# A two-layer network on one core: the loops over the batch written out, the scan's first step and two products of the output mixture moved into the stage before, one activation-table load fewer per unit

## The chip, the cores and the metric

One core of one Trainium2 chip. The metric is the device time of one execution in microseconds (us), the median of the runs shown. The engines are named as in the profile: PE is the matmul engine, PEld its weight loads, DVE the vector engine, ACT the scalar engine, POOL the third elementwise engine, SP the engine that issues most DMAs. A name with a q behind it (PEq, SPq) is that engine's sequencer.

## The reference, cut to what matters

The input x is 4 batches of 2048 tokens of 256 floats, all in fp32. Two layers, each a sequence mixer and a feed-forward part, each with a residual sum and a normalisation behind it:

```
x = _layernorm(x + _L0_attn_ref(x, ...))   # a wave field: projections, a long convolution per head, a gate
x = _layernorm(x + _L0_ffn_ref(x, ...))    # a mixture of attention heads, below
x = _layernorm(x + _L1_attn_ref(x, ...))   # a selective state-space scan, below
x = _layernorm(x + _L1_ffn_ref(x, ...))    # 8 experts, on the first 512 tokens only

# _L0_ffn_ref: 16 experts of head size 64, weighed per token by rw
q = einsum('bte,bted->btd', rw, einsum('btc,ecd->bted', hidden_states, q_proj))   # k and v alike
attn = einsum('bqk,bkd->bqd', softmax(causal scores of q and k), v)
mixed = attn[:, :, None, :] * rw[..., None]            # the routed tiles: 16 x 64 values a token
out = einsum('bted,edc->btc', mixed, o_proj)

# _L1_attn_ref: 512 channels, 16 states
x_in, z = split(x @ W_in); x_conv = silu(conv(x_in) + conv_b)
A = -exp(A_log); Bm, Cm = split(x_conv @ W_x); dt = softplus(x_conv @ W_dt + b_dt)
h = exp(dt_t * A) * h + (dt_t * u_t) * B_t;  y_t = sum over the states of h * C_t   # over 2048 tokens
out = ((y + x_conv * D) * silu(z)) @ W_out
```

## The kernel before

The program is written engine by engine: each engine has a list of instructions in a block, engines wait for each other on semaphores, and a block ends with a barrier of all engines. Nothing is planned by a scheduler; the order on each engine is the order in the text.

**Layer 0** is a hardware loop over the 4 batches (`with nc.Fori(0, BATCH) as b`, L372). One pass holds four blocks. `wave_branch` (L409) projects the 2048 tokens in 8 units (PE at L443, ACT at L519 to L526, DVE at L556 to L579; PE may start the projections of unit u only after DVE's deposit L559 of unit u-2), while POOL adds a bias to all of `tok` in one instruction (L421) as soon as the DMA of `tok` has landed. `head_mixture` has the routed projections (L653), the causal attention (L854) and the output mixture (L980). In the attention block the 16 tiles of 128 tokens run one after another: PE forms scores, DVE takes their maximum (L922 to L929), ACT the exponential (L961), PE turns the probabilities and multiplies them with v (L909, L894), DVE divides and writes `attn` (L933 to L938, semaphore `ou`). POOL does nothing in it. In the mixture block POOL forms the routed tile `mix` of each 128 tokens (L997; two buffers), PE turns it (L1023), ACT and DVE split it into two parts (L1077, L1045), and PE multiplies it with the output weights (L1012).

At the end of each pass POOL clears the pass's semaphores between two barriers (`clear`, L61 and L62), and every engine adds to a register, compares and branches back (L372).

**Layer 1** does the projections of the first batch in a block of their own (L1131), then a hardware loop of 3 passes (`nc.Fori(0, BATCH - 1)`, L1175). A pass is one block (L1180): the scan of a batch, the output of that batch, the projections of the next. The last scan and output stand behind the loop. Each pass and the first block end in `clear` too.

`projection` has 8 units (two halves of the sequence by four groups of 128 channels, U = 8, AHEAD = 6). The input projections run 6 units ahead; then, unit by unit, PE multiplies for `dt` (L1327), DVE clips (`clip`, L1507), ACT takes Exp and Ln (`exp_ln`, L1437 and L1439), DVE finishes (`softplus`, L1514 and L1517; semaphore `du`, which frees PE's bank two units on). For units 6 and 7 of the input projections ACT has Silu of unit v-1 (L1417) and the exp_ln of unit v-6 in turn, so its function table changes to and fro. At the end, with the last units of `dt`, ACT forms the decay of the scan's first step (`first_decay`, L1450) and the first two steps' products with B (L1458), and PE turns the first of these into banks 4 to 7 (`first_to_channels`, L1375).

`selective_scan` has 64 steps (4 quarters of the sequence by 16 states). For step s, ACT makes the decay `da` (L1679, two buffers) and B times `dtu` (L1672), PE turns the latter into the channels' layout (L1605), DVE scans four groups of 128 channels (L1736, semaphore `sd`), POOL multiplies h with C in two instructions of two groups each (L1720, three buffers, semaphore `hr`), PE adds these up over the states (L1624, with L1630; semaphore `yr`). At the start of a quarter ACT copies the sums of the quarter before (`keep_y`, L1690) when its last step is added up.

The whole order of DVE in a projection's last half, which the change touches:

```
for v in range(U - AHEAD, U):
    softplus(v)
    ...
    if v + 1 < U:
        clip(v + 1)
```

Of the kernel before, what the change touches and what calls it, by code (L numbers as in the profile page):

```python
# [14 lines left out]
P = 128  # L15
# [158 lines left out]
def layer0(nc, t, out, top, tile, sem, sems, clear, release, bank, ident, ones, half_pow, layer_norm, kpad, x2_dram,  # L174
           x2T_dram):
    with ExitStack() as L:
# [10 lines left out]
        simn = tile(L, "simn", [P, KC, P])  # L187
# [5 lines left out]
        with ExitStack() as s:  # L193
# [24 lines left out]
            with nc.Block() as block:  # L218
# [22 lines left out]
                def _(pool):  # L241
                    pool.iota(ti[:, :], pattern=[[1, FIELD]], base=0, channel_multiplier=0).then_inc(iota_ready, 1)
                    pool.memset(simn[:, :, EXPERTS:P], 0.0)
# [128 lines left out]
        with nc.Fori(0, BATCH) as b:  # L372
# [245 lines left out]
def head_mixture(nc, t, b, s, tile, sem, bank, ident, half_pow, tok, xT, wmoh, wo, simn, gate_sig, causal, ident_bf,  # L618
# [4 lines left out]
    attn = tile(s, "attn", [P, TILES, EHD])  # L623
    heads = s.enter_context(ExitStack())
# [215 lines left out]
    with ExitStack() as g:  # L840
        prob = tile(g, "prob", [P, 2, SEQ])
        probT = tile(g, "probT", [P, 2, CHUNK])
        mx, den = tile(g, "mx", [P, TILES, CHUNKS]), tile(g, "den", [P, TILES, CHUNKS])
        mneg, dsum = tile(g, "mneg", [P, TILES]), tile(g, "dsum", [P, TILES])
# [9 lines left out]
        with nc.Block() as block:  # L854
            @block.sync
            def _(sp):

                sp.dma_start(xT[:, :, :], t["xT"][(b + 1) % BATCH].rearrange("(k p) n -> p k n", p=P))\
                  .then_inc(sem("next_xT"), 16)
                sp.wait_ge(sem("next_xT"), 16)  # L860

# [8 lines left out]
            def _(pe):  # L870
# [28 lines left out]
                for i in range(TILES):  # L899
                    if i + 1 < TILES:  # L900
                        scores(i + 1)
                    for n in range(first[i], first[i + 1]):
# [4 lines left out]
                        for j in range(keys // P):  # L907
                            a = c * CHUNK + j * P
                            last = pe.transpose(bank(4 + n % 2)[:, j * P:(j + 1) * P], prob[:, i % 2, a:a + P],  # L909
# [7 lines left out]
            def _(dve):  # L917
                def maximum(i):
                    for n in range(first[i], first[i + 1]):
                        _, c, keys = chunks[n]  # L920
                        dve.wait_ge(sr, n + 1)
                        dve.reduce_max(mx[:, i, c:c + 1], bank(c)[:, 0:keys], axis=AX.X)  # L922
                    dve.drain()
                    top = mx[:, i, 0:1]
                    if first[i + 1] - first[i] > 1:
                        top = mneg[:, i:i + 1]
                        dve.reduce_max(top, mx[:, i, 0:first[i + 1] - first[i]], axis=AX.X)
# [28 lines left out]
            def _(act):  # L956
                for i in range(TILES):
                    act.wait_ge(mr, i + 1)
                    for n in range(first[i], first[i + 1]):
                        _, c, keys = chunks[n]  # L960
                        act.activation(prob[:, i % 2, c * CHUNK:c * CHUNK + keys], bank(c)[:, 0:keys], ACT.Exp,  # L961
# [10 lines left out]
    with ExitStack() as g:  # L972
        x2T = tile(g, "x2T_out", [P, KC, SEQ])
        mix = tile(g, "mix", [P, 2, EXPERTS, EHD])
        mix_hi, mix_lo = (tile(g, n, [P, 2, 8, P], F32R) for n in ("mix_hi", "mix_lo"))
        mr, tr, th, tc, yr, yu = (sem(n) for n in (
            "mix_ready", "mix_tr", "mix_hi_ready", "mix_lo_ready", "o_ready", "o_used"))
        passes = [(x, part, k) for k in range(8) for x, part in ((mix_hi, 0), (mix_hi, 1), (mix_lo, 0))]
        ln2 = layer_norm("ln2", g, tok, x2T)
        with nc.Block() as block:  # L980
# [12 lines left out]
            def _(pool):  # L993
                for i in range(TILES):
                    if i >= 2:
                        pool.wait_ge(tr, 2 * i - 2)
                    pool.tensor_tensor(mix[:, i % 2, :, :],  # L997
                                       attn[:, i, :].unsqueeze(1).broadcast_to([P, EXPERTS, EHD]),
                                       rw[:, i, :].unsqueeze(2).broadcast_to([P, EXPERTS, EHD]), ALU.mult)\
                        .then_inc(mr, 1)  # L1000
# [5 lines left out]
            def _(pe):  # L1006
# [9 lines left out]
                for i in range(TILES):  # L1016
                    pe.wait_ge(mr, i + 1)
# [68 lines left out]
def layer1(nc, t, out, top, tile, sem, sems, clear, bank, ident, ones, layer_norm, x2_dram, x2T_dram, bc_dram):  # L1086
    with ExitStack() as L:
        kept = tile(L, "kept", [P, MOE_TOK // P, D])
        with ExitStack() as W:
# [12 lines left out]
            with ExitStack() as s:  # L1102
# [72 lines left out]
                with nc.Fori(0, BATCH - 1) as it:  # L1175
# [83 lines left out]
def projection(nc, tile, sem, bank, ident, xT, w_x_in, w_dt, w_x, cw, cb, bdt, a_neg, bc_dram, u, dt, dtu, b_cols,  # L1259
# [20 lines left out]
    class Steps:  # L1280
# [212 lines left out]
        def vector(dve):  # L1493
# [40 lines left out]
            for v in range(U - AHEAD, U):  # L1534
# [4 lines left out]
                if v + 1 < U:  # L1539
                    clip(v + 1)  # L1540
# [627 lines left out]
```

## Time and profile before

| what | value |
|---|---|
| median of 3 runs | 3732.65 us (3730.20 to 3733.83) |
| the profiled execution, its own time | 3733.13 us |
| its span, first to last instruction | 3731.3 us, so 1.8 us lie around it |
| mean granted clock of PE | 0.962 of full speed |
| busy: PE, DVE, ACT, POOL | 3299.7, 2690.4, 2018.3, 1546.2 us |
| layer 0, four passes | first matmul of a pass at 35.45, 448.09, 861.37, 1273.89 us |
| layer 1, first scan of a batch on DVE | at 1805.08, 2285.31, a third pass, and 3238.84 us |

A timeline row reads: start in us, length in us, engine, line, operation, out<-in, shapes, how many instructions are merged, and in brackets the engine's idle time before it with what ended it. "issue" in brackets means that the profile shows nothing the engine waited for. PE's clock is granted at one of two levels, 1.2 and 2.4 GHz; a share of 0.76 is a mixture of both.

### The profile page before, as it was taken

The numbers are of one execution on the slowest core, as the hardware profiler recorded it, in microseconds if no ns is written. First come the engines' busy times: TensorE is split into PE (matmuls) and PEld (weight loads), VectorE is DVE, ScalarE is ACT, GpSimd is POOL, SyncE is SP. The second block draws the span as 40 slices with busy tenths as digits, with TensorE's granted clock in tenths as the row PEclk, the third lists the DMA queues.
The fourth block names the chain that finished last, engine by engine and source line by source line (L and its number), as shares of the span: only waits on it lengthen the run. The fifth ranks groups of instructions, "written<-read, shape, count | busy, mean of one in ns | idle before, by whom it ended". The sixth has DMA issues, their size and how long they took to land. (4 is left out here: it accounts for less than half of the span.)

```text
span 3731.3 us, 53569 instructions
## 1 busy us (share of the span) xinstructions
PE 3299.7 (88%) x19676; PEld 2562.2 (69%) x19676; DVE 2690.4 (72%) x4602; ACT 2018.3 (54%) x3256; POOL 1546.2 (41%) x765
## 2 busy tenths in 40 slices
PE   6898889998999889998888998888988889888877
PEld 2687758794778658783687745877558875488756
DVE  5676567654775567654899767997669985699948
ACT  4224232333224332324899547997379982799812
POOL 1100410031101310030699604997039980299915
PEclk9998999999999999998999999999999999999989
DMA  4000100001000200002111210112101122011230
GB/s 151 1 1 24 69 1 1 23 20 50 1 3 22 69 1 1 23 35 67 35 56 57 80 39 28 56 57 82 44 20 57 56 67 67 13 57 56 72 96 7
DMA packets 103563, 155.30 MB, mean 42 GB/s; under 512 B 15832, under 2 KB 54624, under 8 KB 101744
## 3 DMA queue, kind: packets, MB, share of 16 engines
q1 hardware_dynamic: 101552, 151.60, 12.6%
q8 instruction: 166, 2.72, 0.3%
q14 instruction: 117, 0.96, 0.1%
q10 hardware_dynamic: 1728, 0.02, 0.0%
HBM read 124.81 MB, written 26.78 MB: 41 GB/s over the span
## 5 line engine op out<-in xcount | busy, mean ns | idle before, releaser
L1720 POOL TENSOR_TENSOR hc<-h,c_sb 128x1024 f32<-128x1024 f32 x344 | 811.4, 2384 | 457.5 <-DVE h L1736 449.9
L1736 DVE TENSOR_TENSOR_SCAN h<-da,state,PS 128x512 f32<-128x512 f32 x768 | 902.2, 1257 | 18.7 <-PE PS L1605 13.5
L1605 PE MATMUL PS<-ident,tok 128*128 128x128 f32 x4032 | 598.6, 280 | 145.6 <-DVE h L1736 96.8
L1605 PEld LDWEIGHTS PS<-ident,tok 128*128 128x128 f32 x4032 | 453.5, 142 | 231.0 <-DVE h L1736 171.1
L1679 ACT ACTIVATE da<-dt,a_neg 128x2048 f32<-128x2048 f32 x252 | 505.9, 2008 | 20.7 <-issue 10.4
L1672 ACT ACTIVATE tok<-dtu,b_cols 128x512 f32<-128x512 f32 x768 | 492.4, 725 | 0.0
L1720 POOL TENSOR_TENSOR kept<-h,c_sb 128x1024 f32<-128x1024 f32 x168 | 400.9, 2386 | 3.3 <-PE PS L1630 3.3
L779 DVE SCALAR_TENSOR_TENSOR acc<-PS,rw,acc 128x192 f32<-128x192 f32 x768 | 283.6, 413 | 139.6 <-PE PS L697 75.9
L1624 PE MATMUL PS<-ident,hc 128*128 128x128 f32 x2752 | 357.3, 273 | 10.9 <-ACT dtu L1690 7.3
L122 POOL TENSOR_TENSOR ln_rstd<-ln_var,eps_pow 128x4 f32<-128x4 f32 x50 | 55.2, 1104 | 655.4 <-DVE ln_var L115 432.2
L1624 PEld LDWEIGHTS PS<-ident,hc 128*128 128x128 f32 x2752 | 310.1, 141 | 18.7 <-ACT dtu L1690 9.2
L997 POOL TENSOR_TENSOR mix<-attn,rw 128x1024 f32<-128x1024 f32 x64 | 121.4, 1905 | 442.3 <-POOLq L854 390.1
L1736 DVE TENSOR_TENSOR_SCAN h<-da,PS 128x512 f32<-128x512 f32 x256 | 285.2, 1195 | 9.9 <-issue 8.1
L697 PE MATMUL PS<-wmoh_hi,xhi 128*128 128x512 f32 x768 | 252.2, 410 | 12.6 <-POOL xlo L661 12.6
L443 PE MATMUL PS<-xT,wqkvg 128*128 128x512 f32 x512 | 230.9, 613 | 34.0 <-issue 17.9
L697 PE MATMUL PS<-wmoh_lo,xhi 128*128 128x512 f32 x768 | 247.1, 403 | 0.0
L697 PE MATMUL PS<-wmoh_hi,xlo 128*128 128x512 f32 x768 | 245.7, 401 | 0.0
L1327 PE MATMUL PS<-u,w_dt 128*128 128x512 f32 x512 | 229.6, 605 | 15.4 <-DVE dt L1514 15.4
L661 POOL TENSOR_TENSOR xlo<-xT,xhi 128x256 fp32r<-128x256 f32 x64 | 47.3, 742 | 464.5 <-ACT xhi L803 464.5
L443 PEld LDWEIGHTS PS<-xT,wqkvg 128*128 128x128 f32 x512 | 100.1, 197 | 162.8 <-issue 156.6
L1327 PEld LDWEIGHTS PS<-u,w_dt 128*128 128x128 f32 x512 | 97.8, 193 | 140.6 <-issue 121.9
L1624 PE MATMUL PS<-ident,kept 128*128 128x128 f32 x1344 | 175.1, 273 | 6.6 <-ACT shared L1690 5.1
(277 smaller groups left out, 6144.6 us busy)
## 6 DMA issues: line engine op xcount, KB each, us to landing
c_sb<-bc_rows SPq DMA_DIRECT2D x256, 256.0 KB, 3.1
xT<-in_xT SPq DMA_DIRECT2D x5, 2048.0 KB, 7.6
tok<-in_x SPq DMA_DIRECT2D x4, 2048.0 KB, 9.5
x_after_layer<-tok SPq DMA_DIRECT2D x16, 512.0 KB, 2.9
xT_after_layer<-x2T_out SPq DMA_DIRECT2D x16, 512.0 KB, 2.7
tok<-x_after_layer SPq DMA_DIRECT2D x16, 512.0 KB, 5.4
out<-tok SPq DMA_DIRECT2D x16, 512.0 KB, 3.0
x2T<-xT_after_layer SPq DMA_DIRECT2D x12, 512.0 KB, 3.9
```

The costliest lines, as they stand in the source:

```text
L122: pool.tensor_tensor(rstd[:, w], var[:, w], eps_pow[:, w], ALU.pow).then_inc(rstd_ready, 1)
L443: last = pe.matmul(bank(4 * (u % 2) + kind), wqkvg[:, k, m * P:(m + 1) * P], xT[:, k, n * CHUNK:(n + 1) * CHUNK], start=(k == 0), stop=(k ...
L697: last = pe.matmul(bank(j), x[:, i % 2, k, :], wmoh[part][:, k, j * CHUNK:(j + 1) * CHUNK], start=(q == 0), stop=(q == len(passes) - 1))
L779: op = dve.scalar_tensor_tensor(acc[:, i % 2, e % 4, :], expert(e), rw[:, i, e:e + 1], acc[:, i % 2, e % 4, :], ALU.mult, ALU.add)
L997: pool.tensor_tensor(mix[:, i % 2, :, :], attn[:, i, :].unsqueeze(1).broadcast_to([P, EXPERTS, EHD]), rw[:, i, :].unsqueeze(2).broadcast_t ...
L1327: last = pe.matmul(bank(where + j)[0:rows, :], weights(k), u[:, k, n * CHUNK:(n + 1) * CHUNK], start=(k == 0), stop=(k == KI - 1))
L1605: op = pe.transpose(fill_bank(x)[:, c * P:(c + 1) * P], bt_at[s_ % 2][:, c, m * P:(m + 1) * P], ident[:, :])
L1624: op = pe.matmul(bank(Y + c)[:, m * P:(m + 1) * P], hc_at[(2 * s_ + j) % 3][:, i, c * P:(c + 1) * P], ident[:, :], start=(n == 0 and m == ...
L1672: act.activation(bt_at[s_ % 2][:, c, :], turned(q)[:, c, :], ACT.Copy, scale=b_cols[:, 4 * q + c, n:n + 1]).then_inc(pd, 1)
L1679: act.activation(da[:, s_ % 2, :, :], dt[:, :, span(q)], ACT.Exp, scale=a_neg[:, n:n + 1]).then_inc(dr, 1)
L1720: pool.tensor_tensor(hc_at[p % 3], h[:, s_ % 2, 2 * j:2 * j + 2, :], c_sb[:, s_ % 3, :].unsqueeze(1).broadcast_to([P, 2, CHUNK]), ALU.mult)\
L1736: dve.tensor_tensor_scan(h[:, s_ % 2, m, :], da[:, s_ % 2, m, :], fill_bank(("b", s_, m)), first, ALU.mult, ALU.add).then_inc(sd, 1)
```

## The change

Both loops become Python loops, so the passes stand in the program one behind another; addresses that came from a register become constants. `mix` moves from the mixture block to the whole of `head_mixture`, and POOL forms its first two tiles in the attention block, each after `attn` of its tile is written. The probabilities of even tiles get a smaller buffer, `mx` two slots, `mneg` and `dsum` the buffers `ss` and `rs`, and `simn` loses its padding with the memset of it. In `projection`, ACT loads the table that has both Exp and Ln ahead of `exp_ln` in the loop over units 6 and 7; DVE does the scan of step 0 after `softplus(6)` and ahead of `clip(7)`; ACT forms the decay of step 1 as well, after the second products with B. In `selective_scan` step 0's scan and step 1's decay are gone, and all counts of `sd` and `dr` are one step lower.

```diff
-        with nc.Fori(0, BATCH) as b:
+        for b in range(BATCH):
...
+    def spread(pool, i):
+        pool.tensor_tensor(mix[:, i % 2, :, :],
+                           attn[:, i, :].unsqueeze(1).broadcast_to([P, EXPERTS, EHD]),
+                           rw[:, i, :].unsqueeze(2).broadcast_to([P, EXPERTS, EHD]), ALU.mult).then_inc(mixed, 1)
...
+            @block.gpsimd
+            def _(pool):
+                for i in range(2):
+                    pool.wait_ge(ou, i + 1)
+                    spread(pool, i)
...
                 for i in range(TILES):
                     if i >= 2:
                         pool.wait_ge(tr, 2 * i - 2)
-                    pool.tensor_tensor(mix[:, i % 2, :, :],
...
+                        spread(pool, i)
...
-                with nc.Fori(0, BATCH - 1) as it:
+                for it in range(BATCH - 1):
...
+            def first_decay(n):
+                act.activation(da[:, n, :, :], dt[:, :, 0:CHUNK], ACT.Exp, scale=a_neg[:, n:n + 1]).then_inc(hd, 1)
...
                 silu(v - 1)
+                act.preload_act_table_set("natural_log_exp_and_others")
                 exp_ln(v - AHEAD)
...
-            first_decay()
+            first_decays()
             first_times_b(0)
             exp_ln(KI + 2)
             first_times_b(1)
+            first_decay(1)
             exp_ln(KI + 3)
...
+            def first_scan():
+                dve.wait_ge(hd, 1)
+                dve.wait_ge(hb, 1)
+                for m in range(KI):
+                    dve.tensor_tensor_scan(h[:, 0, m, :], da[:, 0, m, :], bank(4 + m), 0.0, ALU.mult, ALU.add)
...
+                if v == U - 2:
+                    first_scan()
                 if v + 1 < U:
                     clip(v + 1)
...
                 if kind == "b":
-                    pe.wait_ge(sd, KI * i + j + 1)
+                    if i:
+                        pe.wait_ge(sd, KI * (i - 1) + j + 1)
...
-                if s_ + 1 < S:
+                if 2 <= s_ + 1 < S:
                     decay(s_ + 1)
...
-                    pool.wait_ge(sd, KI * s_ + 2 * j + 2)
+                    if s_:
+                        pool.wait_ge(sd, KI * (s_ - 1) + 2 * j + 2)
...
-            for s_, (q, n) in enumerate(steps):
+            for s_, (q, n) in list(enumerate(steps))[1:]:
```

## Rows read from the trace of the kernel before

**Rows 1.** One line's instructions, layer 0's loop edge: duration in ns, min/median/max.

```profile
L372 PEldq COMPARE_BRANCH  x4: 79/3454/3895, 444.5 to 1683.3; - x4
```

**Rows 2.** Waits: engine, line, releaser; us in total, times, longest.

```profile
PE PS L443 <- issue: 17.9, 3, 6.3
...
PE PS L443 <- DVE dep L559: 3.1, 3, 1.2
```

**Rows 3.** Timeline, from layer 0's first pass into its second.

```profile
443.01 0.37 SPq L989 DMA_DIRECT2D xT_after_layer<-x2T_out  x1
...
448.09 16.38 PE L443 MATMUL PS<-xT,wqkvg 128*128 128x512 f32 x32 [5.87 <-issue]
...
455.35 8.85 POOL L421 TENSOR_TENSOR tok<-tok,bout 128x4096 f32<-128x4096 f32 x1 [7.80 <-DMA tok<-in_x]
455.59 9.17 DVE L556 SCALAR_TENSOR_TENSOR qf<-feat_tmp 128x512 f32<-128x512 f32 x1 [15.39 <-ACT feat_tmp L520]
```

**Rows 4.** Timeline of PE, first pass of layer 0.

```profile
35.45 57.44 PE L443 MATMUL PS<-xT,wqkvg 128*128 128x512 f32 x128 [12.96 <-PEq L218]
```

**Rows 5.** Timeline, attention block into mixture block, first pass.

```profile
367.81 5.62 POOL L997 TENSOR_TENSOR mix<-attn,rw 128x1024 f32<-128x1024 f32 x3 [98.15 <-POOLq L854]
369.76 1.09 PE L1023 MATMUL PS<-ident,mix 128*128 128x128 f32 x8 [2.58 <-POOL mix L997]
...
371.08 1.29 DVE L1045 TENSOR_TENSOR mix_lo<-PS,mix_hi 128x512 fp32r<-128x512 f32 x2 [3.58 <-ACT mix_hi L1077]
371.62 1.97 PE L1023 MATMUL PS<-ident,mix 128*128 128x128 f32 x8 [0.77 <-POOL mix L997]
...
373.24 0.56 PE L1012 MATMUL PS<-wo_hi,mix_hi 128*128 128x256 f32 x1
```

**Rows 6.** Timeline of DVE, start of the attention block, first pass.

```profile
297.15 0.28 DVE L938 TENSOR_SCALAR attn<-PS,dsum 128x64 f32<-128x64 f32 x1
...
299.70 0.15 DVE L929 TENSOR_SCALAR mneg<-mx 128x1 f32<-128x1 f32 x1
```

**Rows 7.** Timeline, the second projections of layer 1, table loads.

```profile
2230.19 1.28 ACT L1439 ACT_TABLE_LOAD   x1
...
2233.91 1.37 PE L1327 MATMUL PS<-u,w_dt 128*128 128x512 f32 x2 [3.87 <-DVE dt L1514]
```

**Rows 8.** Timeline, end of those projections into the second scan.

```profile
2274.99 1.28 DVE L1507 TENSOR_SCALAR dtu<-PS,bdt 128x1024 f32<-128x1024 f32 x1 [3.76 <-PE PS L1327]
2276.31 1.06 ACT L1437 ACTIVATE dtu<-dtu 128x1024 f32<-128x1024 f32 x1 [5.26 <-DVE dtu L1507]
...
2279.86 1.23 DVE L1517 TENSOR_TENSOR dtu<-dt,u 128x1024 f32<-128x1024 f32 x1
...
2285.31 3.44 DVE L1736 TENSOR_TENSOR_SCAN h<-da,PS 128x512 f32<-128x512 f32 x3 [4.22 <-issue]
...
2287.72 2.36 POOL L1720 TENSOR_TENSOR hc<-h,c_sb 128x1024 f32<-128x1024 f32 x1 [111.44 <-DVE h L1736]
```

**Rows 9.** Timeline, out of layer 1's loop into the last scan.

```profile
3236.59 1.23 DVE L1517 TENSOR_TENSOR dtu<-dt,u 128x1024 f32<-128x1024 f32 x1
3238.78 2.00 ACT L1679 ACTIVATE da<-dt,a_neg 128x2048 f32<-128x2048 f32 x1 [2.07 <-PEq L62]
...
3241.25 2.37 POOL L1720 TENSOR_TENSOR hc<-h,c_sb 128x1024 f32<-128x1024 f32 x1 [106.55 <-DVE h L1736]
```

**Rows 10.** Timeline, first block of layer 1 into the first scan.

```profile
1803.47 0.87 DVE L1172 TENSOR_SCALAR skip<-ident,dskip 128x128 f32<-128x128 f32 x4
...
1807.49 2.37 POOL L1720 TENSOR_TENSOR hc<-h,c_sb 128x1024 f32<-128x1024 f32 x1 [122.48 <-DVE h L1736]
```

**Rows 11.** Stretches of the second scan: length; PE, PEld, DVE, ACT, POOL busy; PEclk; DMA.

```profile
2286.00:2300.00 14.00, 12.91 (x79) 10.22 (x80) 14.00 (x14) 13.77 (x19) 12.28 (x6) 0.76 0.14 40
2300.00:2590.00 290.00, 253.82 (x2121) 230.89 (x2120) 282.11 (x243) 275.62 (x366) 286.58 (x124) 1.00 0.20 61
```

**Rows 12.** Timeline of the second scan, end of its first quarter.

```profile
2363.83 2.07 ACT L1690 ACTIVATE shared<-PS 128x512 f32<-128x512 f32 x4 [0.76 <-PE PS L1630]
```

More of the change, by code:

```diff
@@ L186, in layer0 @@
         cct = tile(L, "cct", [P, KC, D])
-        simn = tile(L, "simn", [P, KC, P])
+        simn = tile(L, "simn", [P, KC, EXPERTS])
         gate_sig = tile(L, "gate_sig", [P, EXPERTS])
@@ L623, in head_mixture @@
     attn = tile(s, "attn", [P, TILES, EHD])
+    mix = tile(s, "mix", [P, 2, EXPERTS, EHD])
+    mixed = sem("mix_ready")
+    def spread(pool, i):
+        pool.tensor_tensor(mix[:, i % 2, :, :],
+                           attn[:, i, :].unsqueeze(1).broadcast_to([P, EXPERTS, EHD]),
+                           rw[:, i, :].unsqueeze(2).broadcast_to([P, EXPERTS, EHD]), ALU.mult).then_inc(mixed, 1)
     heads = s.enter_context(ExitStack())
@@ L840, in head_mixture @@
     with ExitStack() as g:
-        prob = tile(g, "prob", [P, 2, SEQ])
+        prob_even, prob_odd = tile(g, "prob_even", [P, SEQ - P]), tile(g, "prob_odd", [P, SEQ])
+        prob = [prob_even, prob_odd]
         probT = tile(g, "probT", [P, 2, CHUNK])
-        mx, den = tile(g, "mx", [P, TILES, CHUNKS]), tile(g, "den", [P, TILES, CHUNKS])
-        mneg, dsum = tile(g, "mneg", [P, TILES]), tile(g, "dsum", [P, TILES])
+        mx, den = tile(g, "mx", [P, 2, CHUNKS]), tile(g, "den", [P, TILES, CHUNKS])
+        mneg, dsum = ss, rs
         scale = 1.0 / math.sqrt(EHD)
@@ L908, in _ @@
                             a = c * CHUNK + j * P
-                            last = pe.transpose(bank(4 + n % 2)[:, j * P:(j + 1) * P], prob[:, i % 2, a:a + P],
+                            last = pe.transpose(bank(4 + n % 2)[:, j * P:(j + 1) * P], prob[i % 2][:, a:a + P],
                                                 ident[:, :])
@@ L921, in maximum @@
                         dve.wait_ge(sr, n + 1)
-                        dve.reduce_max(mx[:, i, c:c + 1], bank(c)[:, 0:keys], axis=AX.X)
+                        dve.reduce_max(mx[:, i % 2, c:c + 1], bank(c)[:, 0:keys], axis=AX.X)
                     dve.drain()
-                    top = mx[:, i, 0:1]
+                    top = mx[:, i % 2, 0:1]
                     if first[i + 1] - first[i] > 1:
                         top = mneg[:, i:i + 1]
-                        dve.reduce_max(top, mx[:, i, 0:first[i + 1] - first[i]], axis=AX.X)
+                        dve.reduce_max(top, mx[:, i % 2, 0:first[i + 1] - first[i]], axis=AX.X)
                         dve.drain()
@@ L960, in _ @@
                         _, c, keys = chunks[n]
-                        act.activation(prob[:, i % 2, c * CHUNK:c * CHUNK + keys], bank(c)[:, 0:keys], ACT.Exp,
+                        act.activation(prob[i % 2][:, c * CHUNK:c * CHUNK + keys], bank(c)[:, 0:keys], ACT.Exp,
                                        bias=mneg[:, i:i + 1], scale=scale, accum_out=den[:, i, c:c + 1])\
@@ L973, in head_mixture @@
         x2T = tile(g, "x2T_out", [P, KC, SEQ])
-        mix = tile(g, "mix", [P, 2, EXPERTS, EHD])
         mix_hi, mix_lo = (tile(g, n, [P, 2, 8, P], F32R) for n in ("mix_hi", "mix_lo"))
-        mr, tr, th, tc, yr, yu = (sem(n) for n in (
-            "mix_ready", "mix_tr", "mix_hi_ready", "mix_lo_ready", "o_ready", "o_used"))
+        tr, th, tc, yr, yu = (sem(n) for n in (
+            "mix_tr", "mix_hi_ready", "mix_lo_ready", "o_ready", "o_used"))
         passes = [(x, part, k) for k in range(8) for x, part in ((mix_hi, 0), (mix_hi, 1), (mix_lo, 0))]
@@ L1016, in _ @@
                 for i in range(TILES):
-                    pe.wait_ge(mr, i + 1)
+                    pe.wait_ge(mixed, i + 1)
                     if i >= 2:
@@ L1449, in first_decay @@
                     act.wait_ge(first.a_neg, 1)
-                act.activation(da[:, 0, :, :], dt[:, :, 0:CHUNK], ACT.Exp, scale=a_neg[:, 0:1])
+                first_decay(0)
+            def first_decay(n):
+                act.activation(da[:, n, :, :], dt[:, :, 0:CHUNK], ACT.Exp, scale=a_neg[:, n:n + 1]).then_inc(hd, 1)
             def first_times_b(n):
@@ L1676, in decay @@
                 q, n = steps[s_]
-                if s_ >= 2:
-                    act.wait_ge(sd, KI * (s_ - 1))
+                if s_ >= 3:
+                    act.wait_ge(sd, KI * (s_ - 2))
                 act.activation(da[:, s_ % 2, :, :], dt[:, :, span(q)], ACT.Exp, scale=a_neg[:, n:n + 1]).then_inc(dr, 1)
```

18 lines of the change are left out of this document (8 added, 10 removed).

## The prediction

> **What bounds the kernel now.** The chain that ended last reaches back only through the experts, so I read the kernel stage by stage: first the stretches (who is busy in each), then the timeline at each edge that the change touches (who starts last there, and what let it go), then the waits (how often the same idle piece returns).
>
> Layer 0 is PE's: its projections run without a gap in the first pass [rows 4], and in a pass the idle pieces are at block edges. The reader is to see three of them. At the loop's back edge PE's branch takes 3.5 us in the median, though the exit of the same loop takes 79 ns [rows 1]; PE then starts for no reason that the profile shows ("issue") 5.87 us after its last work, 17.9 us in three passes [rows 2, 3]. A little later DVE stands in one instruction of 9.17 us while POOL adds the bias [rows 3], and PE waits for its result, 3.1 us in three passes [rows 2]. And in front of the output mixture PE waits 2.58 us for POOL's first product, then 0.77 us for the second [rows 5].
>
> In layer 1's scan four engines are close to full: DVE 282, POOL 287, ACT 276 and PE 254 of 290 us [rows 11]. The one that starts last is POOL: its first product begins at 2287.72, behind two DVE scans that begin at 2285.31 [rows 8]. At the first quarter's end ACT copies the sums and has waited 0.76 us for PE's last addition [rows 12], which follows POOL's product; so the quarter is as long as POOL's products, and a scan ends earlier by what POOL starts earlier.
>
> In the projections of layer 1 PE waits 3.87 us for DVE, which waits for ACT's Ln behind a table load of 1.28 us [rows 7]. From there to the end PE has little idle time, so this wait lies on the path.
>
> **The change part by part.** The sum is made against the profiled execution's 3733.1 us, 0.5 us over the median shown.
>
> *Layer 0's loop.* Three back edges go. What stays is the barrier. Its price I take from layer 1's loop exit, where no branch back is taken: DVE ends at 3236.59 + 1.23 = 3237.82 and ACT's first instruction, which waits for nothing else, starts at 3238.78, 0.96 us later [rows 9]. In layer 0 the last to arrive is SP, at 443.01 + 0.37; so PE would start at 444.34 instead of 448.09, 3.75 us earlier [rows 3]. The three idle pieces are 17.9 us, a mean of 5.97 where this one is 5.87, so three edges give 3 x 3.75 + 0.3 = 11.5 us. DVE's collision with POOL stays, since the DMA of `tok` and so the 8.85 us instruction come no earlier; but PE is then 3.75 us further on, much as in the first pass, where it runs through 57.44 us without a wait [rows 4]. DVE would have written its first deposit ahead of the collision; POOL's instruction ends 455.35 + 8.85 - 444.34 = 19.9 us after PE's start, the second deposit follows within 2 to 3 us, and PE needs it after three units of 57.44 / 8 = 7.2 us, at 21.6 or later. I count the 3.1 us of waits as gained [rows 2]. Together 14.6 us; bounds 11.5, if the wait only moves, and 15.8, if each pass gets the first one's pace.
>
> *Two products in the attention block.* Each takes 5.62 / 3 = 1.9 us on POOL [rows 5], which does nothing in that block. PE then turns the first tile 0.1 us behind the barrier, at 367.8 instead of 369.76, and the second right behind it. ACT and DVE have the first tile ready 371.08 + 1.29 - 369.76 = 2.6 us after that, at 370.4; PE begins to multiply then and not at 373.24: 2.8 us [rows 5]. The second tile's turn took 1.97 us against the first one's 1.09 for the same work, a spell at the lower clock behind the wait; without that wait up to 0.5 us more. I take 3.1 us, four times 12.4; bounds 2.0 (the first wait alone) and 3.35 (both).
> What can these products cost? The first may run as soon as `attn` is written, at 297.43, so to about 299.4; DVE's next instruction with input and output in SBUF is at 299.70 [rows 6], so I take nothing. If they did meet, DVE would stand up to 1.9 us a product, 15.2 us in all. That such a meeting stalls DVE shows in the 9.17 us [rows 3].
> The Trainium skill says in "GPSIMD Engine Reference", Key points, that GpSimd shares its SBUF interfaces with VectorE, and contends with instructions that have two SBUF inputs or run in a two-port mode. DVE's 9.17 us agree; whether L929 is in such a mode no row shows, and by the rule its worst is the 15.2 us just named.
>
> *Table loads.* Before exp_ln of units 6 and 7 two loads become one. For the second of these the load that goes stands directly ahead of the Ln that DVE and then PE wait for: 1.28 us earlier [rows 7]. The other one is covered, since ACT next waits for PE's projection. Four projections: 5.1 us; bounds 0 (loads remain) and 5.1.
> The Trainium skill gives about 2.7 us for a table load ("ScalarE: Activation LUTs", Table sets: the hidden batching unit); by that the four would give 10.8 us and the sum would end 5.7 us lower. The measured 1.28 us decides.
>
> *Step 0's scan and step 1's decay in the projections' tail.* DVE is idle for 3.76 us ahead of clip(7) [rows 8], waiting for PE. Three scans take 3.44 us, spaced by 1.1, so four take 4.6 [rows 8]; with a wait or two clip(7) comes 0.9 us late, and behind it the last Exp, Ln and DVE's two instructions, which set the block's end: -0.9 us, four times -3.6. Bounds: nothing, and 4 x 4.6 = 18 if that idle time were gone. Step 1's decay is 2.0 us on ACT [rows 9], in front of which 5.26 us are idle [rows 8]: nothing. Behind ACT only Exp is queued, which waits for DVE anyway.
>
> *The scan's start.* POOL needs neither a DVE scan nor a branch any more. DVE ends at 2281.09; 0.9 us of barrier later POOL can start, at 2282.0 instead of 2287.72: 5.7 us, at two edges 11.5 [rows 8]. At the last scan, where there was no branch back, it is 3241.25 - 3237.82 - 0.9 = 2.5 [rows 9], at the first 1807.49 - 1804.34 - 0.9 = 2.3 [rows 10]. Together 16.3 (bounds: 7, two branches of 3.5 alone [rows 1], and 17). Will the others follow? POOL's third product needs step 1's scan, 4.7 us on; PE turns four tiles for it with no wait, DVE needs 4.6 us from the first. ACT has one decay fewer. Yes, if PE's clock allows it.
>
> The memset, smaller buffers and constant addresses cost nothing and give nothing: POOL's and SP's first work in a block waits for a DMA, as the bias does [rows 3].
>
> Sum: 14.6 + 12.4 + 5.1 - 3.6 + 16.3 = 44.8; 3733.1 - 44.8 = 3688.
>
> **The rivals.**
> *The pause moves along.* If straight code paused at each pass's start as the branch does, layer 0 would give nothing and the two inner scan edges 3.5 us less: 14.6 + 7 = 21.6 less, 3710. For it: the pause is of unknown cause in the profile. Against: the first pass, which no branch precedes, starts without one and runs as fast.
> *PE is too slow at the scan's start.* The granted clock is 0.76 in the first 14 us of the scan [rows 11], so 0.24 x 14 x 2 = 6.7 us at the lower level. If PE then held POOL's third and fourth products by 2.5 us a scan, 10 us go: 3698. Against: PE starts 4 to 5 us earlier too, and its clock with it.
> *POOL and DVE meet in the attention block*: 15.2 us, 3703. The gap to L929 is only 0.3 us, but a short overlap costs only its length.
> *The table set doesn't take*, and the loads stay: 5.1 us, 3693. Against: the same call ahead of the later units is followed by no load.
> *Slower:* PE stays at the lower clock in the scan. At full clock PE is busy 253.82 of 290 us [rows 11], so at half clock the same work takes 507.6: each us of scan at half clock loses 1 - 290 / 507.6 = 0.43 us. The gain of 45 us is used up by 105 us of it, 26 a scan on top of the 7 now. For it: the change gives PE more work right behind an idle barrier. Against: that stretch ends at full clock within 14 us in the trace.
>
> **How the numbers follow.** The forecast 0.75, its own range 3681 to 3694 by the bounds of its terms; the pause 0.08 (3710), the clock at the scan's start 0.06 (3698), the meeting 0.05 (3703), the loads 0.03 (3693), slower 0.03. The range 3680 to 3704 holds all but the first and last of these. Runs of this kernel lie within 0.1% of each other, so 0.2% or 7.5 us is about what can be told from no change: all cases but the last are faster by more. Faster 0.95, same 0.02, slower 0.03.
>
> **What would show it.** Right: no idle piece ahead of L443 but about 2 us, and no wait there for L559 in passes 2 to 4; PE's wait for `mix` gone; one load for each exp_ln of the first two units and 2.6 us instead of 3.87 ahead of the fourth `dt` product; clip(7) under a us late; POOL's first product 0.9 us behind DVE's last instruction of the projections, and POOL's products back to back from there to the first quarter's end. Wrong, if POOL shows new idle pieces in the first steps of a scan, if DVE has long instructions in the attention block, or if an idle piece of 3 us returns inside the straight code.

## The result and the profile after

The changed kernel takes 3666.28 us (median; 3664.82 to 3668.62) against 3732.93 before: a ratio of 0.9823, 95% interval 0.9806 to 0.984. That is 66.6 us less, where the forecast was 44.8 less and its range ended at 3680. Its profiled execution took 3667.67 us, with a span of 3665.9 (before 3731.3) and a mean granted clock of 0.967 (before 0.962).

All the marks that the prediction named for its own steps are there. At layer 0's edge, timeline of the changed kernel:

```profile
435.24 0.36 SPq L1002 DMA_DIRECT2D xT_after_layer<-x2T_out  x1
...
436.62 8.81 PE L442 MATMUL PS<-xT,wqkvg 128*128 128x512 f32 x14 [2.04 <-PEq L62]
...
445.91 8.89 POOL L420 TENSOR_TENSOR tok<-tok,bout 128x4096 f32<-128x4096 f32 x1 [6.08 <-DMA tok<-in_x]
445.94 9.21 DVE L544 COPY conv<-dep 128x128 f32<-128x128 f32 x3
```

PE starts 1.02 us behind SP's last issue, where it took 4.71 [rows 3]. DVE still stands for 8.9 us beside POOL's bias, now in one copy (the longest of the three in the row); but among the waits of PE the one for `dep` [rows 2] is gone. From the attention block into the mixture, and POOL's product in all passes (one line's instructions; ns, min/median/max):

```profile
363.08 0.28 DVE L952 TENSOR_SCALAR attn<-PS,rs 128x64 f32<-128x64 f32 x1 [0.95 <-PE PS L908]
363.69 1.94 PE L1033 MATMUL PS<-ident,mix 128*128 128x128 f32 x16 [0.65 <-PEq L862]
...
364.83 3.77 POOL L627 TENSOR_TENSOR mix<-attn,rw 128x1024 f32<-128x1024 f32 x2 [64.90 <-PE PS L1033]
...
366.32 0.39 PE L1022 MATMUL PS<-wo_hi,mix_hi 128*128 128x256 f32 x1 [0.70 <-DVE mix_lo L1055]
```

```profile
L627 POOL TENSOR_TENSOR mix<-attn,rw x64: 1896/1906/1909, 294.8 to 1623.7; 128x1024 f32<-128x1024 f32 x64
```

Both tiles are turned in 1.94 us, and PE no longer waits for `mix` (2.58 and 0.77 us before [rows 5]). In the attention block DVE's small instructions keep their 0.15 and 0.28 us in all 64 tiles, so no meeting of POOL and DVE shows there. Ahead of the `dt` products, and from the last of them into the second scan:

```profile
2182.61 1.28 ACT L1487 ACT_TABLE_LOAD   x1
...
2183.91 1.06 ACT L1448 ACTIVATE dtu<-dtu 128x1024 f32<-128x1024 f32 x1
2184.99 1.06 ACT L1450 ACTIVATE dtu<-dtu 128x1024 f32<-128x1024 f32 x1
...
2187.42 2.84 PE L1338 MATMUL PS<-u,w_dt 128*128 128x512 f32 x6 [2.58 <-DVE dt L1530]
...
2222.97 4.55 DVE L1539 TENSOR_TENSOR_SCAN h<-da,PS 128x512 f32<-128x512 f32 x4
2227.43 1.26 DVE L1523 TENSOR_SCALAR dtu<-PS,bdt 128x1024 f32<-128x1024 f32 x1
...
2232.28 1.23 DVE L1533 TENSOR_TENSOR dtu<-dt,u 128x1024 f32<-128x1024 f32 x1
...
2234.34 4.70 POOL L1747 TENSOR_TENSOR hc<-h,c_sb 128x1024 f32<-128x1024 f32 x2 [101.58 <-POOLq L62]
```

One load stands ahead of Exp (L1448), none ahead of Ln (L1450), and PE waits 2.58 us where it waited 3.87 [rows 7]. The first scan runs in DVE's idle time, clip(7) has lost its 3.76 us of idle time [rows 8] and starts 0.66 us behind the last `dt` product, where it started 0.04 us behind it. POOL starts 0.83 us behind DVE's last instruction and then has no idle piece up to the first quarter's end. From its first product to its last the second scan takes 301.6 us for 301.5 before. Its first 14 us and the 290 behind them (columns as in [rows 11]; the granted clock is the third number from the end):

```profile
2232.60:2246.60 14.00, 10.58 (x76) 9.66 (x77) 12.02 (x11) 12.27 (x18) 12.26 (x6) 0.88 0.13 44
2246.60:2536.60 290.00, 253.32 (x2124) 231.32 (x2123) 281.62 (x243) 275.91 (x366) 286.44 (x124) 1.00 0.19 60
```

So where do 20 us more come from? I took every stage from its first row to its last in both timelines and subtracted, all passes together:

```
stage                                         forecast  measured (us gained)
loop edges of layer 0 (3)                        11.5      12.5
wave part to the first routed product (4)         3.1       3.3
routed projections (4)                            0        11.7
attention (4)                                     0        -3.1
mixture (4)                                      12.4      13.8
dt projections (4)                                5.1      10.2
last dt product to POOL's first product (4)      12.7      14.0
rest                                              0         3.0
sum                                              44.8      65.4
```

The routed projections run from their first product to their last, the attention from there to the last `attn`. Four terms hold to 1.4 us or better. Three rows have no term in the forecast, and one is twice its size. Of the rest, 1.7 us lie in the input projections of layer 1's second batch. The missing term of the routed projections shows best. ACT rounds one input tile for each routed tile, so the time from its first to its last instruction, over their count less one, is the pace of a tile. The line of `xhi`, steady part of the second pass, first before, then after:

```profile
L803 ACT ACTIVATE xhi<-xT x12: 417/418/420, 587.3 to 682.1; 128x256 fp32r<-128x256 f32 x12
```

```profile
L810 ACT ACTIVATE xhi<-xT x11: 417/417/418, 581.9 to 666.6; 128x256 fp32r<-128x256 f32 x11
```

94.8 / 11 = 8.62 us became 84.7 / 10 = 8.47 us, for the same 36 matmuls, in which PE is back to back at a granted clock of 1.00 in both kernels: from start to start they take mostly 231 and 236 ns before, 226, 229 and 232 after. Times 16 tiles and four passes this is 9.6 us. The attention block, which the forecast took to stay as long, got longer in passes 2 to 4; its first 20 us in passes 2 and 3 (length, PE busy, PEclk, DMA), before and after:

```profile
703.50:723.50 20.00, 14.49 (x78) 0.69 0.29 106
1117.00:1137.00 20.00, 14.98 (x82) 0.71 0.29 106
```

```profile
687.50:707.50 20.00, 15.57 (x69) 0.57 0.28 106
1090.60:1110.60 20.00, 16.07 (x74) 0.58 0.29 106
```

PE is busy for longer and does less: 0.57 means 17 of the 20 us at the lower clock of 1.2 GHz, 0.69 means 12. POOL's two products are not the reason: in products_alone (below), which has them too, the four attention blocks are together 0.8 us shorter than before.

### The profile page after: what moved, and what is told of

Read it like the earlier page. It is cut to its first block and busy times, and to the rows that moved or that the text cites. A ratio compares the mean times of both kernels' runs of the same rounds, so it can differ in the third digit from the quotient of the medians.

```text
span 3665.9 us, 53312 instructions
## 1 busy us (share of the span) xinstructions
PE 3273.9 (89%) x19676; PEld 2563.4 (70%) x19676; DVE 2691.8 (73%) x4602; ACT 2001.0 (55%) x3245; POOL 1545.6 (42%) x764
## 5 line engine op out<-in xcount | busy, mean ns | idle before, releaser
L1763 DVE TENSOR_TENSOR_SCAN h<-da,state,PS 128x512 f32<-128x512 f32 x768 | 902.2, 1256 | 17.6 <-PE PS L1630 12.4
L1630 PE MATMUL PS<-ident,tok 128*128 128x128 f32 x4032 | 591.1, 280 | 142.2 <-DVE h L1763 70.1
L1704 ACT ACTIVATE da<-dt,a_neg 128x2048 f32<-128x2048 f32 x248 | 497.8, 2007 | 5.0 <-DVE h L1763 4.6
L1763 DVE TENSOR_TENSOR_SCAN h<-da,PS 128x512 f32<-128x512 f32 x240 | 269.1, 1197 | 10.7 <-PE PS L1630 10.7
L1338 PE MATMUL PS<-u,w_dt 128*128 128x512 f32 x512 | 224.5, 594 | 10.3 <-DVE dt L1530 10.3
```

The source lines that it names most:

```text
L1338: last = pe.matmul(bank(where + j)[0:rows, :], weights(k), u[:, k, n * CHUNK:(n + 1) * CHUNK], start=(k == 0), stop=(k == KI - 1))
L1630: op = pe.transpose(fill_bank(x)[:, c * P:(c + 1) * P], bt_at[s_ % 2][:, c, m * P:(m + 1) * P], ident[:, :])
L1704: act.activation(da[:, s_ % 2, :, :], dt[:, :, span(q)], ACT.Exp, scale=a_neg[:, n:n + 1]).then_inc(dr, 1)
L1763: dve.tensor_tensor_scan(h[:, s_ % 2, m, :], da[:, s_ % 2, m, :], fill_bank(("b", s_, m)), first, ALU.mult, ALU.add).then_inc(sd, 1)
```

## The experiments

Fifteen kernels. My theories: the change moved two tiles in SBUF, and PE's pace hangs on their address; and idle time of PE costs twice, once as idle time, and again as a stretch at the lower clock behind it. The rivals: the pace belongs to the straight instruction stream, and the second 1.69 us of a `dt` wait to the table load itself. The ratios are to the kernel before, run again beside each group of kernels; its median lay between 3730.9 and 3732.9 us, so a difference between kernels of two groups is known to some 2 us.

### One part of the change alone

loops_alone writes out both loops of the kernel before, and nothing else:

```
-        with nc.Fori(0, BATCH) as b:
+        for b in range(BATCH):
...
-                with nc.Fori(0, BATCH - 1) as it:
+                for it in range(BATCH - 1):
```

> The kernel before with nothing but its two loops written out. Edges: 12.5 us in layer 0 (3.9 to 4.5 at each of three passes) and about 3 from the wave part, where the gate features and the first table product no longer start together; some 1.7 in the projections into layer 1. If the faster routed projections of the changed kernel (8.47 us a tile where 8.62 stood, about 2.1 a pass) come from the addresses of their tiles, which here stay, the tiles keep 8.62 and the whole gains 15 to 18 us (3715 to 3718). If they come from the instruction stream that has no loop any more, the tiles fall to 8.47 and the whole gains 24 to 29 us (3704 to 3709).

3705.37 us, ratio 0.993 (0.9913 to 0.9946). The tile stays at 8.62 us, so the pace is not the instruction stream's. The total lies in the rival's range all the same. For the most part that is because I had left out layer 1: the stages gain 12.45 us at layer 0's edges and 3.37 and 3.02 at the two inner scan starts, 19 of the 22.6 us by which its profiled span is shorter. The profiled execution (3710.53 us, mean clock 0.962) was the longest of four, though; the others took 3704 to 3706 at 0.966. So some 8 of the median's 27 us are not placed; the clock points to less time at the lower level, but no trace of those executions shows where.

products_alone moves the two products (`mix` allocated ahead of the attention's tiles, `spread` called on POOL in the attention block, and the smaller `simn`, `prob`, `mx` and shared buffers that make room), with both loops kept.

> The kernel before with nothing but the two first products formed in the attention block, and with the tiles' places in SBUF that this needs. The mixture gains 3.1 to 3.5 us a pass (12.4 to 14 in all). If the routed projections' pace hangs on where their tiles lie, it falls from 8.62 to 8.47 us a tile here and gives 8 to 12 us more: 3707 to 3713. If it belongs to the written-out loops, the tiles stay at 8.62 and the time is 3718 to 3722.

3707.93 us, 0.9938 (0.9921 to 0.9954), as my theory had it. The mixture gains 14.1 us, the routed projections 9.9, with tiles of 8.47 us.

table_alone adds one line ahead of `exp_ln(v - AHEAD)`:

```
+                act.preload_act_table_set("natural_log_exp_and_others")
```

> The kernel before with nothing but the added table preload, so that Exp and Ln of one unit share a table. If only the loads count (1.28 us each, four of them on the path), it gains 5.1 us: 3727 to 3728. If the longer wait before each of these dt projections also brought TensorE's lower clock for 3.4 us behind it (1.7 us each, at three of the four), the shorter wait leaves it at the full clock and the gain is 10.2 us: 3722 to 3723.

3721.04 us, 0.9971 (0.9961 to 0.9982), 1 us under the range of the second case: the dt projections gain 2.98, 2.98, 2.98 and 1.28 us, 10.2, the changed kernel's own figures. Seven us of PE from the end of the wait (length, PE busy, PEclk, DMA), before and in table_alone:

```profile
2233.90:2240.90 7.00, 6.99 (x13) 0.76 0.01 2
```

```profile
2226.70:2233.70 7.00, 6.94 (x16) 1.00 0.01 2
```

A clock of 0.76 is 0.24 x 7 x 2 = 3.4 us at the lower level, in which PE does half, so 1.7 us late. Behind the shorter wait it stays at the full clock.

scan_alone moves the first scan (`first_scan`, `first_decay(1)`, and the scan's counts that follow from it), with loops and loads kept.

> The kernel before with nothing but the scan's first step moved into the projections' tail (with the second decay). If the four scan starts are what they were worked out to be, less 0.9 us of tail each, it gains 12.7 us: 3719 to 3721. If a shorter pause of TensorE at the scan's start also takes away part of the stretch at the lower clock there (10.2 us of it before, 3.4 after), a start gains up to 3.4 us more where the next step hangs on TensorE, and the whole is 3707 to 3716. If the step only moves along and POOL's first product starts where it started, nothing: 3732.

3724.15 us, 0.9978 (0.9969 to 0.9988), in none of the ranges. The starts gain 1.84, 4.85, 4.53 and 1.86 us, but in the second and third scan 3.22 and 3.14 are lost again at once. Timeline there:

```profile
2277.52 4.65 POOL L1736 TENSOR_TENSOR hc<-h,c_sb 128x1024 f32<-128x1024 f32 x2 [105.25 <-POOLq L62]
2280.75 4.22 PE L1619 MATMUL PS<-ident,tok 128*128 128x128 f32 x24 [6.06 <-issue]
2280.79 2.56 ACT L1686 ACTIVATE tok<-shared,b_cols 128x512 f32<-128x512 f32 x4 [5.78 <-issue]
...
2284.32 2.37 POOL L1736 TENSOR_TENSOR kept<-h,c_sb 128x1024 f32<-128x1024 f32 x1 [2.15 <-DVE h L1752]
```

POOL passes the loop's edge quickly, PE and ACT start 3.2 us behind it ("issue"), and POOL's third product waits for what they feed.

### The branch or the moved step

loop1 writes out layer 1's loop alone (the second edit of loops_alone); scan_loop1 is scan_alone with it.

> The kernel before with nothing but the loop of layer 1 written out. In loops_alone the second and third scan's first product came 3.37 and 3.03 us sooner than the dt projections ahead of it. If these are the branch at the loop's edge and nothing else, the same 6.4 us are found here, and with nothing in layer 0 but its chance of some 2 us: 3723 to 3727. If they came with layer 0, nothing: 3730 to 3733.

> The first step moved, and the loop of layer 1 written out, with all else as before. In scan_alone the second and third scan's first product came 4.85 and 4.54 us sooner, and the next four products gave 3.2 us of each back, behind a branch on TensorE and ScalarE that was still there. If the branch took them, they stay here: scan starts of 1.9, 5.0, 4.8 and 1.9 us, 13.6 in all, 3716 to 3720. If the second step is late for another reason, the two starts stay at 1.6 and 1.4 beside the branch's own 6.4 us, and the products behind the first show the same loss of 3.2.

loop1: 3725.68 us, 0.9983 (0.9974 to 0.9993); its inner starts gain 3.37 and 3.04. scan_loop1: 3715.18 us, 0.9955 (0.9938 to 0.9972), 1 us under its range; its starts gain 1.91, 5.20, 4.87 and 1.99, 14.0 in all and the changed kernel's to 0.01, and nothing is lost behind them. PE now starts beside POOL:

```profile
2277.86 4.70 POOL L1736 TENSOR_TENSOR hc<-h,c_sb 128x1024 f32<-128x1024 f32 x2 [104.55 <-POOLq L62]
2277.88 4.48 PE L1619 MATMUL PS<-ident,tok 128*128 128x128 f32 x24 [2.50 <-PEq L62]
```

loop1's four starts gain 6.6 us together, so of the 14.0 us 6.6 are the loop's, and 7.3 the moved step's.

### Where two tiles lie

xhi and xlo (2048 bytes a partition each) lay at 216128 and 218176, and lie 7296 bytes higher in the changed kernel, behind `mix`. pad gives them the new addresses in the kernel before:

```
+        tile(g, "pad", [P, 1824])
         lg, ex, fb, rep = (tile(g, n, [P, TILES, EXPERTS]) for n in ("lg", "ex", "fb", "rep"))
```

x_back gives them the old ones in the changed kernel (`qk` and 384 bytes come ahead of them, `acc` behind). x_first puts them first in their block, at 209024; x_2048 behind `lg` and 896 bytes, at 210944, a multiple of 2048.

> The kernel before with nothing but an unused tile of 7296 bytes a partition put ahead of the routed projections' small tiles, so that the rounded inputs xhi and xlo lie at the addresses of the changed kernel (223424 and 225472 in place of 216128 and 218176), while xT and all else stay. If the steady routed tile's pace is set by where these tiles lie, it falls from 8.62 to 8.47 us and the whole gains 8 to 10 us: 3722 to 3725. If it is set by xT's address, by the narrower simn or by anything else of the change, the tile stays at 8.62 us and the time at 3731 to 3734.

> The changed kernel with nothing but xhi and xlo back at the addresses that they had before (216128 and 218176); acc, acc2 and qk move a few kilobytes to make room. If the address of the two rounded inputs itself sets the pace, the tile goes back to 8.62 us and the time rises by 8 to 10 us, to 3674 to 3677. If it was the neighbours (acc, acc2, qk) or xT that mattered, the tile stays at 8.47 us and the time at 3666.

> The changed kernel with xhi and xlo first among the routed projections' small tiles, at 209024 and 211072. Which addresses are good is not known: two are seen so far, 8.62 us a tile at 216128 and 8.47 at 223424. If there are just these two paces, the tile shows one of them and the time is 3666 or 3671 to 3676; if the pace varies with the address, a third value appears, 8.2 to 8.8 us, with 2.3 us a pass for each 0.15 us of a tile.

> The changed kernel with xhi and xlo at 210944 and 212992, multiples of 2048 bytes, so that a stationary operand of 512 bytes a partition never straddles a multiple of 512. If the pace hangs on such straddling, the tile falls below 8.47 us, to 8.2 to 8.4, and the time to 3655 to 3664. If not, it shows one of the two paces seen, 8.47 or 8.62 us, and the time is 3666 or 3671 to 3676.

The line of `xhi` in pad, x_back, x_first and x_2048, in this order:

```profile
L804 ACT ACTIVATE xhi<-xT x11: 418/418/418, 593.4 to 678.1; 128x256 fp32r<-128x256 f32 x11
```

```profile
L811 ACT ACTIVATE xhi<-xT x12: 417/418/419, 577.1 to 671.9; 128x256 fp32r<-128x256 f32 x12
```

```profile
L810 ACT ACTIVATE xhi<-xT x12: 417/417/418, 576.1 to 670.7; 128x256 fp32r<-128x256 f32 x12
```

```profile
L812 ACT ACTIVATE xhi<-xT x11: 417/417/418, 582.3 to 666.7; 128x256 fp32r<-128x256 f32 x11
```

8.47, 8.62, 8.60 and 8.44 us a tile. An unused tile makes the old kernel's routed projections as fast as the new one's, and the old address makes the new kernel's as slow as they were. In each of these kernels other small tiles of the block (`acc`, `acc2`, `qk`) move along, and VectorE, ScalarE or POOL reading and writing those could be what slows PE. The traces speak against it. Of the 1496 short steps from one matmul's start to the next that the steady tiles of each kernel have, 84 to 88 fall where no other engine has an instruction under way. Over these few the mean step is 233.4 ns before and 233.2 in x_back, 229.0 in the changed kernel and 228.8 in pad, as over all (233.3, 233.3, 228.9, 228.9). What PE reads from SBUF in them is xhi or xlo and the weights, and between the kernel before and pad only xhi and xlo of these moved. pad took 3719.05 us (0.9966, 0.9954 to 0.9979; its routed projections gain 10.3), 3 us under the range. x_back took 3671.33 (0.9842, 0.9825 to 0.9858), 5 us above the changed kernel (7, if each is set against the kernel before of its own group) where I expected 8 to 10: its routed projections lose 9.2 us, but its attention blocks gain 5.4. Their windows, as above:

```profile
693.50:713.50 20.00, 14.85 (x85) 0.74 0.28 106
1097.00:1117.00 20.00, 15.46 (x88) 0.74 0.29 106
```

The same attention code ran at 0.74 here and at 0.57 in the changed kernel (0.69 before): how long PE stays at the lower clock there changes with what ran ahead of it, and no run shows by what rule. So in the changed kernel the address's 9 us come with a loss of some 5 that is no property of the block; in products_alone they come without it.

x_first (3670.54 us, 0.9837, 0.982 to 0.9853) shows that there are more than two paces. x_2048 (3659.55, 0.9805, 0.9788 to 0.9821) is 6.7 us below the changed kernel, but my idea of straddled multiples of 512 bytes does not carry it: its tile is only 0.03 us faster, 2 us in all, and the rest lies mostly where PE starts at the lower clock: its attention blocks are 3.0 us shorter than the changed kernel's, its edges 1.6. What makes an address good stays open.

### Idle time and the lower clock

warm_dt and warm_dt_4 are the kernel before, loads and all, with products that nobody reads ahead of the 3.87 us wait, six and four of them:

```
+                if v == 3:
+                    pe.wait_ge(cp, 7)
+                    for _ in range(6):
+                        pe.matmul(bank(4), w_dt[:, 0, 0:P], u[:, 0, 0:CHUNK], start=True, stop=True)
                 if v >= 2:
                     pe.wait_ge(du, v - 1)
```

> The kernel before, loads and all, with six matmuls whose product nobody reads, issued into a free bank ahead of the 3.87 us wait in each dt projection; they end inside the wait, so that the wait's end is not moved. If the 1.69 us per start that table_alone gained beyond the load's 1.28 came from the 3.4 us at the lower clock behind the wait, three of four starts keep the full clock and gain 1.7 us each although every load is still there: 5 us, 3726 to 3729. If those 1.69 us belong to the load itself, nothing is gained: 3732.

> As warm_dt, with four filler matmuls in place of six: a filler took 0.86 us there, so that six lasted 5.15 us and held TensorE 1.0 us past the end of its 3.87 us wait; four last 3.44 us and end inside it. If the lower clock behind the wait is worth 1.69 us apart from the load, three of the four starts now gain all of it (0.67 us was left of it in warm_dt) and the fourth nothing: 5 us in the dt projections with every load in place. If the 0.67 us came from elsewhere, it stays 0.67.

With six, the wait was overrun by 1.0 us; 0.67 us was left of the gain at three starts, and the fourth lost 1.0 (3727.2 us, 0.9988, 0.9978 to 0.9997; that this lies in the expected range is luck). With four, the dt projections gain 1.70, 1.69, 1.70 and nothing (3724.5 us, 0.9981, 0.9971 to 0.999). Timeline, and the seven us behind the wait, of warm_dt_4:

```profile
2223.28 3.60 PE L1362 MATMUL PS<-u,w_dt 128*128 128x512 f32 x8
2223.58 1.28 ACT L1443 ACT_TABLE_LOAD   x1
...
2227.30 4.13 PE L1327 MATMUL PS<-u,w_dt 128*128 128x512 f32 x9 [0.43 <-DVE dt L1518]
```

```profile
2227.30:2234.30 7.00, 7.00 (x17) 1.00 0.00 0
```

The load is there, the wait ends where it did, and the 1.7 us are gone: they were the clock's, not the load's.

### A version faster than the changed kernel

warm puts such products into PE's idle time in the changed kernel: 22 at the mixture's end, 17 in the wave part's tail and 4 ahead of the first routed tile, 14 at the routed projections' end, 17 in the first four attention tiles. warm_2 has 7 in the wave part's tail and none in the attention block. both keeps only those at the mixture's end and the routed projections' end, and has x_2048's addresses:

```
+                pe.wait_ge(pa, 4 * (TILES - 1) + 3)
+                busy(0, 11)
                 flip(TILES - 1)
+                busy(0, 3)
...
                 project(TILES - 1)
+                for _ in range(18):
+                    pe.matmul(bank(0), wo[0][:, 0, 0:P], wmoh[0][:, 0, 0:CHUNK], start=True, stop=True)
                 ln2.transpose(pe, 3)
+                for _ in range(4):
+                    pe.matmul(bank(0), wo[0][:, 0, 0:P], wmoh[0][:, 0, 0:CHUNK], start=True, stop=True)
```

> The changed kernel with matmuls whose product nobody reads put into TensorE's idle time at three places of each layer-0 pass: the end of the mixture (22 of them), the tail of the wave part with the start of the routed projections (21), and the end of the routed projections with the first four attention tiles (31). If stretches at the lower clock behind idle time are what holds these places, the wave part starts some 1 us sooner and runs its first tiles at the full clock (about 3.5 us a pass together), the first routed tile falls from 14.6 to 9 to 12 us, and the attention block ends 2 to 5 us sooner: 30 to 45 us in all, 3621 to 3636. If the places are held by the other engines, the fillers only take TensorE's idle time and the time stays at 3666, or rises by up to 10 us where a filler holds up the next product.

> As warm, with fewer fillers where they had held up products: two in place of five at the two places of the wave part's tail and three in place of seven behind it, and none in the attention block; those at the mixture's end and at the routed projections' end and start stay. warm showed 3.2 us gained a pass at the mixture's end and the next pass's first tiles, 2.7 at the first routed tile, and 4.0 lost in the wave part's tail and up to 4.4 in the attention block. Without the losses the gains should stand: about 20 us, 3640 to 3655. If the gains hung on the fillers taken out, the time stays at 3664 to 3670.

> The changed kernel with xhi and xlo at multiples of 2048 as in x_2048, and of warm_2 only the fillers at the mixture's end and at the routed projections' end (those in the wave part's tail and ahead of the first routed tile are out, which in warm_2 cost 1.65 us a pass net). From x_2048's and warm_2's passes: 6.7 and 14.8 us below the changed kernel, plus 6.6 from the fillers left out: 3638 to 3646. If the two gains are the same low-clock time counted twice, no better than warm_2: 3650 to 3653.

warm gained nothing: 3669.89 us (0.9836, 0.982 to 0.9852). Its routed projections gain 10.5 us and the edges 2.4, but the wave part loses 9.8 and the attention 8.5, where such fillers held up products that were ready: in the first pass the second tile's probabilities are written at 292.99 and turned at 296.22, behind five fillers. warm_2 took 3651.5 (0.9783, 0.9767 to 0.9799), both 3646.36 (0.9774, 0.9758 to 0.9791), 19.9 us below the changed kernel and just above the expected range. Timeline of both at layer 0's first edge, and ten us from the pass's start, of the changed kernel and of both:

```profile
426.65 4.27 PE L1052 MATMUL PS<-wmoh_hi,wo_hi 128*128 128x512 f32 x18
431.30 1.09 PE L141 MATMUL PS<-ident,tok 128*128 128x128 f32 x8 [0.37 <-DVE tok L128]
432.15 1.18 PE L1055 MATMUL PS<-wmoh_hi,wo_hi 128*128 128x512 f32 x4
434.48 1.95 PE L442 MATMUL PS<-xT,wqkvg 128*128 128x512 f32 x4 [1.15 <-PEq L62]
```

```profile
436.60:446.60 10.00, 9.98 (x18) 0.74 0.72 245
```

```profile
434.40:444.40 10.00, 9.92 (x23) 1.00 0.76 247
```

The eight transposes take 1.09 us where they took 1.97 in the changed kernel, and the next pass starts at the full clock. The two gains (6.7 and 14.8 us) add up in the main; the 6.6 us hoped for from the fillers left out did not come.

## Why the prediction was wrong

*Most of its own terms held.* Edges 12.5 us for 11.5, the wave part 3.3 for 3.1, the mixture 13.8 for 12.4 (just over its bound of 13.4), the scan starts 14.0 for 12.7 with the tail's delay (0.6 us where 0.9 was taken). No rival came about: the pause did not move into the straight code, PE held up no product at a scan's start and reached the full clock (0.88 in the first 14 us, then 1.00), POOL and DVE did not meet, and the loads went. Each edge of layer 0 gained 3.9 to 4.5 us. The Trainium skill says in "Runtime: NRT & Kernel Launch", Instruction fetch mechanics, that a taken branch whose target isn't in the instruction window stalls for a fetch; it gives no size, and no row here shows a fetch, so the pause's cause stays open.

*The step that failed* is the sentence on the "smaller buffers and constant addresses", that they "cost nothing and give nothing". I looked there for engines that start sooner and not for instructions that get faster. The moved `mix` (8192 bytes) and the narrower `simn` (896 bytes less) shifted xhi and xlo by 7296 bytes, and the routed projections, PE-bound for 140 us a pass, gained 11.7 us: 9 to 10 by the pace (pad, x_back), the rest by the clock in the first two tiles. In these runs PE's pace hangs on where its stationary operand lies, 8.44 to 8.62 us a tile. The Trainium skill says in "SBUF — State Buffer", SBUF: two separate sides, that PE's reads never wait for another engine. The traces agree: the difference is the same in the steps in which no other engine works. What inside PE's own reading hangs on the address, no run shows.

*The term that was mis-sized* is the table loads: 5.1 us taken, 10.2 measured. The count and the 1.28 us were right; the 1.69 us at the lower clock behind three of the four waits were not in it (table_alone, warm_dt_4). The upper bound was as wrong as the value. All upper bounds together come to 51.3 us, the lower end of the forecast's own range; all lower bounds come to some 8 us, so its upper end, 3694, was not made of them as the text says. In the mixture I had seen the same thing in the second tile's 1.97 us [rows 5] and took 0.3 us for it; by products_alone's 14.1 us it is 14.1 / 4 - 2.8 = 0.7 a pass.

*The clock also took some back*: 3.1 us in the attention block. x_back and x_2048, with the same attention code, lose less or nothing; what sets the length of the stretch there is not shown. Part of the measured sum is chance of this kind: the same code of layer 0 was 0.3 to 3.4 us shorter in the profiled executions of the six kernels that leave it alone (table_alone, scan_alone, loop1, scan_loop1, warm_dt, warm_dt_4) than in that of the kernel before.

## What to carry to other kernels

Where PE is the bound, price a wait that goes at its length plus half of the lower-clock stretch behind it, and look at the granted clock behind every wait, not only at the idle time. A change that allocates ahead of a matmul's operand moves it; compare the pace of the untouched, back-to-back stretches first, since 0.15 us a tile is worth 9 us there, as much as two edges. A few unread products in idle time, short enough to end inside it, are a cheap test of the first, and an unused tile of the second.

## What was not expected of the hardware

The pace of back-to-back matmuls with a stationary operand of 128 x 128 and a moving one of 512 columns depends on the stationary operand's SBUF address: 8.62 us for a tile of 36 at 216128, 8.60 at 209024, 8.47 at 223424, 8.44 at 210944. It does so even while no other engine works. And a loop's edge in the program does not hold up all engines alike: in scan_alone POOL was through it 3.2 us ahead of PE and ACT.
